# Cross-attention main loop: the mixed query block in two halves, sums and values as separate steps

### What is the reference?

```python
def _L0_xattn_ref(x, cond, Wq, bq, Wkv, bkv, Wp, bp):
    q = (x @ Wq + bq).reshape(1, B * N, H, hd)
    kv = (cond @ Wkv + bkv).reshape(1, -1, 2, H, hd)
    k, v = (kv[:, :, 0], kv[:, :, 1])
    ...
    q = _fq_sym(q, axis=-1)
    k = _fq_sym(k, axis=-1)
    v = _fq_sym(v, axis=2)
    attn = jnp.einsum('bhqd,bhkd->bhqk', q, k)
    attn = jax.nn.softmax(attn.astype(jnp.float32), axis=-1)
    attn = _fq_unsigned(attn, axis=-1)     # s = max/255; round(x / s) * s
    out = jnp.einsum('bhqk,bhkd->bhqd', attn, v)
    return out @ Wp + bp
```

### What was edited?

The mixed product, one matmul over all 128 partitions, becomes two matmuls over 64 partitions each that add into one bank; each stands beside the single product of the other head, as steps "low" and "high". The step "product" is split into "total" (waits for the exponential) and "value" (waits for the rounding), in another order. The place of an exponential is freed by its own rounding and its total; the place of a rounded tile by its value product, for which GpSimd now waits. VectorE's five small steps between pairs and ScalarE's copy of the finished groups move with the order.

```diff
--- before.py
+++ after.py
@@ -452,11 +452,12 @@
 EARLY_PARTS = 4 * SIDE_EARLY
 K_SLOTS, V_SLOTS, ROW_SLOTS = 3, 5, 3
 FIRST_PASS = BLOCKS + LAG
-SIDE_PLACES = {("pair", 2): 4, ("one", 1): 3}
+SIDE_PLACES = {("low", 0): 4, ("pair", 2): 3}
 LATE_SIDE_PLACE = "pair", 0
-FIRST_ORDER = (("pair", 0), ("pair", 2), ("one", 0), ("mixed", 0), ("one", 1))
-ORDER = (("score", 0), ("score", 1), ("pair", 0), ("product", 0), ("one", 0), ("pair", 2), ("score", 2), ("score", 3),
-         ("mixed", 0), ("product", 1), ("one", 1))
+FIRST_ORDER = (("pair", 0), ("low", 0), ("high", 0), ("pair", 2))
+ORDER = (("pair", 0), ("total", 0), ("low", 0), ("score", 0), ("score", 1), ("high", 0), ("total", 1), ("pair", 2),
+         ("score", 2), ("value", 0), ("value", 1), ("score", 3))
+FILLS = "pair", "low", "high"
 
 
 def second(T):
@@ -485,7 +486,7 @@
     scoring, again = T < PAIRS * BLOCKS, 0 <= second(T) < PAIRS * BLOCKS
     sides = side_halves(T)
     for what, i in FIRST_ORDER if T < FIRST_PASS else ORDER:
-        if what in ("pair", "one", "mixed") and scoring or what in ("score", "product") and again:
+        if what in FILLS and scoring or what in ("score", "total", "value") and again:
             yield what, i
         if (what, i) == ("pair", 0) and T % BLOCKS == 1 and 0 < T // BLOCKS <= PAIRS:
             yield "maxima", T // BLOCKS - 1
@@ -504,9 +505,15 @@
     at, n = {}, 0
     for T in range(TIMES):
         for what, i in steps(T):
-            if what in ("pair", "one", "mixed"):
+            if what == "pair":
                 at[what, T, i] = n
-                n += 2 if what == "pair" else 1
+                n += 2
+            elif what == "low":
+                at["one", T, 1], at["mixed", T, 0] = n, n + 1
+                n += 2
+            elif what == "high":
+                at["one", T, 0] = n
+                n += 1
             elif what in ("maxima", "fold") or what == "side" and i >= EARLY_PARTS:
                 at[what, i] = n
                 n += 1
@@ -611,7 +618,7 @@
                    "placed stored vlink vzero v_reduced v_scale v_inv v_times v_int v_steps "
                    "q_load q q_link q_halves q_turned q_out q_stored")
         s = k.sems("c0", "side_w side_l0 side_l1 side_l2 k_given k_taken k_st0 k_st1 k_st2 v_given v_taken v_st0 v_st1 v_st2 v_st3 v_st4 side_ones qx qx_zero q_mixed kx_ones w const "
-                   "given taken placed rows link scored2 exp rounded vlink pv pv_sb tail ctx ctxT ctxT_sb y "
+                   "given taken placed low totals rows link scored2 exp rounded vlink pv pv_sb tail ctx ctxT ctxT_sb y "
                    + NORM_SEMS)
         loaded = [cs["l0"], cs["l1"], cs["l2"]]
         ctx_src = d["ctx_T"].rearrange("(c p) n -> p c n", p=128)
@@ -844,6 +851,8 @@
                 k.clear_sems(pool)
                 for n in range(PAIRS * KT):
                     pool.wait_ge(s["exp"], n + 1)
+                    if n >= SLOTS:
+                        pool.wait_ge(s["pv"], (n - SLOTS) // 2 + 1)
                     nc.gpsimd.tensor_scalar(probs[:, n % SLOTS], expo[:, n % SLOTS], ROUND_AT, 1.0,
                                             ALU.add, ALU.mult).then_inc(s["rounded"], 1)
 
@@ -939,18 +948,28 @@
                     first(T, t, 0, n)
                     first(T, t, 1, n + 1)
 
-                def one_head(T, a):
-                    n = place["one", T, a]
+                def half_mixed(T, a):
+                    pair, at = divmod(T, BLOCKS)
+                    of = slice(64 * a, 64 * a + 64)
+                    return nc.tensor.matmul(ring(place["mixed", T, 0])[:, 0:BLOCK], q_mixed[of, pair, :],
+                                            kx[of, pair % 2, at * BLOCK:(at + 1) * BLOCK],
+                                            start=(a == 0), stop=(a == 1), skip_group_check=True)
+
+                def low_mixed(T):
+                    n = place["one", T, 1]
+                    own, other = ring_before[n], ring_before[n + 1]
+                    if own is not None and (other is None or other < own or taken[own][0] != taken[other][0]):
+                        ring_free(n)
+                    ring_free(n + 1)
+                    half_mixed(T, 0).then_inc(s["low"], 1)
+                    first(T, 1, 1, n)
+
+                def high_mixed(T):
+                    n = place["one", T, 0]
                     ring_free(n)
-                    first(T, 1, a, n)
-
-                def mixed(T):
-                    pair, at = divmod(T, BLOCKS)
-                    n = place["mixed", T, 0]
-                    ring_free(n)
-                    nc.tensor.matmul(ring(n)[:, 0:BLOCK], q_mixed[:, pair, :],
-                                     kx[:, pair % 2, at * BLOCK:(at + 1) * BLOCK],
-                                     start=True, stop=True).then_inc(s["given"], 1)
+                    pe.wait_ge(s["low"], T + 1)
+                    half_mixed(T, 1).then_inc(s["given"], 1)
+                    first(T, 1, 0, n)
 
                 def maxima(pair):
 
@@ -1010,17 +1029,23 @@
                                                 qx[of, pair, :], start=True, stop=True)
                     last.then_inc(s["scored2"], 1)
 
-                def product(b):
+                def total_product(b):
 
                     pair, at = divmod(b, KT // 2)
-                    pe.wait_ge(s["rounded"], 2 * b + 2)
+                    pe.wait_ge(s["exp"], 2 * b + 2)
                     if at == 0 and pair > 0:
                         pe.wait_ge(s["pv_sb"], pair)
                     for g in range(4):
                         n = 2 * b + g // 2
-                        nc.tensor.matmul(ps[32 * g:32 * g + 32, 3, 0:TOKENS], total[:],
-                                         expo[:, n % SLOTS, g % 2, :], start=(at == 0), stop=False,
-                                         skip_group_check=True)
+                        last = nc.tensor.matmul(ps[32 * g:32 * g + 32, 3, 0:TOKENS], total[:],
+                                                expo[:, n % SLOTS, g % 2, :], start=(at == 0), stop=False,
+                                                skip_group_check=True)
+                    last.then_inc(s["totals"], 1)
+
+                def value_product(b):
+
+                    pair, at = divmod(b, KT // 2)
+                    pe.wait_ge(s["rounded"], 2 * b + 2)
                     for g in range(4):
                         n, h = 2 * b + g // 2, 2 * pair + g % 2
                         last = nc.tensor.matmul(ps[32 * g:32 * g + HD, 3, 0:TOKENS],
@@ -1065,24 +1090,27 @@
                     for what, i in steps(T):
                         if what == "pair":
                             both_heads(T, i)
-                        elif what == "one":
-                            one_head(T, i)
-                        elif what == "mixed":
-                            mixed(T)
+                        elif what == "low":
+                            low_mixed(T)
+                        elif what == "high":
+                            high_mixed(T)
                         elif what == "maxima":
                             maxima(i)
                         elif what == "side":
                             side(i)
                         elif what == "score":
                             score(n + i)
-                        elif what == "product" and n // 2 + i >= PRODUCT_LAG:
-                            product(n // 2 + i - PRODUCT_LAG)
+                        elif what == "total" and n // 2 + i >= PRODUCT_LAG:
+                            total_product(n // 2 + i - PRODUCT_LAG)
+                        elif what == "value" and n // 2 + i >= PRODUCT_LAG:
+                            value_product(n // 2 + i - PRODUCT_LAG)
                         elif what == "fold":
                             fold_groups(i)
                     if T < 2:
                         behind(turn, ROUNDS, T + 1, 3)
                 for b in range(PAIRS * KT // 2 - PRODUCT_LAG, PAIRS * KT // 2):
-                    product(b)
+                    total_product(b)
+                    value_product(b)
                 fold_groups(PAIRS - 1)
                 keep_busy(nc, k, ps[:, 7, :], 20)
                 pe.wait_ge(s["ctx"], 1)
@@ -1187,7 +1215,7 @@
                 def last_maximum(pair):
 
                     T = (pair + 1) * BLOCKS - 1
-                    return max(place["mixed", T, 0], place["one", T, 1])
+                    return max(place["mixed", T, 0], place["one", T, 0], place["one", T, 1], place["pair", T, 2] + 1)
 
                 def cut_maxima(pair, step):
 
@@ -1257,18 +1285,20 @@
                         if what == "pair":
                             highest(place["pair", T, i], pair, i, at)
                             highest(place["pair", T, i] + 1, pair, 4 + i, at)
-                        elif what == "one":
-                            highest(place["one", T, i], pair, 1 + 4 * i, at)
-                        elif what == "mixed":
```

(18 more changed lines are left out.)

### What does the profiler show before the change?

The page is one execution under the profiler, slowest core; times in us unless marked ns, Lnnn a source line. Parts: engine busy times, 40 slices in busy tenths (PEclk is TensorE's granted clock), DMA queues, the critical chain, the costliest instruction groups (busy, mean ns, idle before and its releaser), DMA issues. The chain is left out here.

```text
span 1922.7 us, 40905 instructions
## 1 busy us (share of the span) xinstructions
PE 1805.3 (94%) x16285; PEld 960.7 (50%) x16285; DVE 1328.1 (69%) x2305; ACT 1127.5 (59%) x1689; POOL 969.3 (50%) x1021
## 2 busy tenths in 40 slices
PE   7989999989999999999999999999999888888898
PEld 3476888857764333333333333333333456666554
DVE  1353777787767999999999999999701255666622
ACT  2170566647615777777777777777777355555311
POOL 1010455559913878878787887878878210000000
PEclk9999999989999999999999999999999999889999
DMA  6002634367763110111011011100010252244000
GB/s 226 0 2 48 140 113 123 114 171 197 196 193 98 25 33 16 23 25 25 14 25 25 13 26 25 22 17 2 10 42 31 66 165 82 95 161 151 3 0 10
DMA packets 93724, 132.34 MB, mean 69 GB/s; under 512 B 9415, under 2 KB 83243, under 8 KB 93180
## 3 DMA queue, kind: packets, MB, share of 16 engines
q1 hardware_dynamic: 92684, 128.39, 24.4%
q10 hardware_dynamic: 864, 1.51, 0.3%
HBM read 89.78 MB, written 38.55 MB: 67 GB/s over the span
## 5 line engine op out<-in xcount | busy, mean ns | idle before, releaser
L1184 DVE TENSOR_REDUCE c_top<-c_ps 128x1 f32<-128x500 f32 x1344 | 823.5, 670 | 83.1 <-PE c_ps L929 49.1
L847 POOL TENSOR_SCALAR c_values<-c_values 125x896 f16<-125x896 f32 x768 | 721.5, 939 | 243.7 <-ACT c_values L1394 211.1
L1394 ACT ACTIVATE c_values<-c_ps 125x896 f32<-125x896 f32 x768 | 660.7, 915 | 213.6 <-PE c_ps L1009 212.9
L1021 PE MATMUL c_ps<-c_values,c_total 125*32 125x448 f32 x3072 | 369.8, 552 | 1.5 <-POOL c_values L847 1.5
L929 PE MATMUL c_ps<-kx,c_qx 64*128 64x500 f16 x1152 | 308.9, 381 | 7.9 <-DVE c_top L1184 5.0
L1009 PE MATMUL c_ps<-c_qx,kx 64*125 64x448 f16 x1536 | 251.4, 360 | 5.1 <-ACT c_values L1394 4.3
L929 PEld LDWEIGHTS c_ps<-kx,c_qx 64*128 64x128 f16 x1152 | 80.8, 93 | 258.6 <-DVE c_top L1184 211.4
L868 PE MATMUL c_ps<-shared_w,c_rows 128*125 128x256 f32 x768 | 183.2, 381 | 0.0
L868 PEld LDWEIGHTS c_ps<-shared_w,c_rows 128*125 128x125 f32 x768 | 144.9, 189 | 24.1 <-issue 0.2
L1026 PE MATMUL c_ps<-c_values 125*16 125x448 f16 x1536 | 144.0, 353 | 0.0
L1009 PEld LDWEIGHTS c_ps<-c_qx,kx 64*125 64x125 f16 x1536 | 110.8, 135 | 58.8 <-ACT c_values L1394 25.2
(11 more groups left out here) (282 smaller groups left out, 2177.2 us busy)
## 6 DMA issues: line engine op xcount, KB each, us to landing
c_rows<-in_ctx_T SPq DMA_DIRECT2D x96, 250.0 KB, 4.0
kx<-k_parts SPq DMA_DIRECT2D x192, 93.8 KB, 3.6
v<-c_halves SPq DMA_DIRECT2D x96, 132.8 KB
c_v<-v SPq DMA_DIRECT2D x16, 796.9 KB
k_parts<-c_parts SPq DMA_DIRECT2D x48, 250.0 KB, 2.6
k_T<-c_kback SPq DMA_DIRECT2D x48, 250.0 KB, 6.8
c_kT<-k_T SPq DMA_DIRECT2D x16, 750.0 KB
f_wgu<-in_f_Wgu SPq DMA_DIRECT2D x2, 1408.0 KB, 17.3
```

What stands on the lines that cost most here:

```text
L847: nc.gpsimd.tensor_scalar(probs[:, n % SLOTS], expo[:, n % SLOTS], ROUND_AT, 1.0, ALU.add, ALU.mult).then_inc(s["rounded"], 1)
L1021: nc.tensor.matmul(ps[32 * g:32 * g + 32, 3, 0:TOKENS], total[:], expo[:, n % SLOTS, g % 2, :], start=(at == 0), stop=False, skip_group_ch ...
L1184: nc.vector.tensor_reduce(top[:, pair % 2, tile, at:at + 1], ring(n)[:, 0:BLOCK], AX.X, ALU.max)\
L1394: nc.scalar.activation(expo[:, n % SLOTS], ps[0:KP, 4 + 2 * (n % 2):6 + 2 * (n % 2), 0:TOKENS], ACT.Exp, scale=UNSCALE, bias=LN255).then_i ...
```

### How long did it take before?

| | before |
|---|---|
| time, median of 3 runs | 1927.78 us (1919.02 to 1935.38) |
| profiled execution: its own time / span | 1924.43 / 1922.7 us |
| mean granted TensorE clock | 0.981 |
| TensorE (PE) busy | 1805.3 us, 94% |
| VectorE (DVE) busy | 1328.1 us, 69% |
| ScalarE (ACT) busy | 1127.5 us, 59% |
| GpSimd (POOL) busy | 969.3 us, 50% |

### What was expected?

The prediction took neither TensorE nor VectorE as the only limit, with VectorE nearly full and gaps from the ring of three banks. Terms of 33, 5 and 5 us summed to 43 us saved, giving 1885 us, range 1852 to 1922.

### Did it help?

Faster: a run takes 3.0% less time than it did.

| | before | after |
|---|---|---|
| time, median | 1924.62 us (4 runs) | 1868.72 us (4 runs, 1860.81 to 1871.02) |
| ratio, 95% interval | | 0.9698 [0.9669, 0.9727] |
| profiled execution: its own time / span | 1924.43 / 1922.7 us | 1867.82 / 1866.1 us |
| mean granted TensorE clock | 0.981 | 0.985 |
| first cut of a pair's maxima to last reduction of a product (168 blocks, 166 of them with both passes) | 794.7 us, 4.730 a block | 746.9 us, 4.446 a block |

The kernel is 3.0% faster.

The account below looks back on a forecast made before the run.

Parts of the forecast that it names:

- That neither engine is the only limit, and that the ring of three banks ties them together: Both passes together: VectorE nearly full, its gaps of 0.35 us a block from three banks that TensorE fills late.
- That a pass is worth 0.19 us, and the block gains 0.2 us: Blocks with both passes: five matmul passes become four, each worth 0.19 us; 0.2 us a block was taken.
- The term of the sum: The 166 blocks with both passes, at 0.2 us each, save 33 us.
- the estimate of VectorE's 4.3: Blocks with both passes: VectorE's seven reductions of 0.614 us take 4.3 us a block, untouched by the change.
- the prediction's ceiling of 0.35 to 0.4 us: Blocks with both passes: with VectorE's 4.3 us untouched, a block can gain at most 0.35 to 0.4 us.
- 5 us in the first blocks, where the first pass runs alone: The 26 blocks before both passes, where projections also feed TensorE: 0.19 us each, 5 us saved.
- 5 us in the last blocks, from places freed separately: The 26 blocks at the end, VectorE nearly without work: separately freed places may save 5 us.
- The way to the other side: Mixed bank idle from "low" to "high" starves VectorE: 0.15 us a block, 25 us, 1953 us; slower by over 1%: 0.08.
- the sum of 43 us: Whole kernel: 33 us with both passes, 5 us in the first blocks and 5 us in the last.

### Why was the prediction right on the time, and where its steps missed?

The forecast was 1885 us with a range of 1852 to 1922; measured were 1868.72 us against 1924.62 before, ratio 0.9698 [0.9669, 0.9727].

**The main cause.** With both passes running, a block is a sequence of TensorE steps, and the change shortened it from 4.730 to 4.446 us: 47.8 us over 168 blocks, of 56.6 us between the two profiled spans. The shortening comes from the mixed product, the one matmul over all 128 rows. By the starts in the timelines it cost 0.57 us a block in the old order: 0.31 for itself, and 0.26 of waiting until VectorE had reduced the product whose bank it needed. The waiting went with the new order, in which even the whole product no longer waits for VectorE. The product's own time went with the two halves, each of which runs beside the single product of the other head. The new order gives 0.26 us back, since its 64-row matmuls and its values stand in more and smaller groups. That leaves 0.31 us in a block without extra work (4.53 to 4.22); over all 168 blocks the mean is 0.284.

**What the halves are worth in the new order.** With the whole product put back into the changed kernel a block took 4.833 us, 0.387 more; with one more half pass instead, 0.225 more (4.671). So about 0.225 us of it is the pass, and the remaining 0.16 us is what the 128-row matmul costs its neighbours; the split is a difference of two runs, the total is measured. In the trace the single behind the 128-row product starts 0.32 us after it, while two half-row products one behind the other on the same rows start 0.23 us apart (1001.54 and 1001.77 us in the kernel with the extra half pass). The Trainium skill, page TensorEngine Tiling (Array Packing), section Tiling Modes, says that a change of the tiling mode, unlike a change of the tile, drains TensorE. The trace agrees as far as these 0.32 against 0.23 us show it.

**The place of the values matters as much as the halves.** In the new order with the mixed product whole the kernel took 1940.93 us, slower than before. With the halves but the values directly behind the totals it took 1926.01 us, the time of before, because TensorE then waited 17.5 us of 200 for VectorE to free a bank. Each of the two, undone alone, loses the whole gain; they do not add. The halves in the old order were not run.

**That neither engine is the only limit, and that the ring of three banks ties them together.** This step was right in kind. With VectorE's reductions cut from 500 to 400 columns, 0.1 us less for each of seven, the old block fell by 0.11 us, to 4.620: one of the seven lay on the path, the one ahead of the mixed product. The waiting was not sized, though. The 52.0 us of 200 that the weight loads stood idle for VectorE are 1.24 us a block and lay mostly under matmuls in progress, and the matmul rows show only 0.5 us. The starts of the matmuls give 0.26 us a block. The same reading explains why the mixed product cut from 500 to 16 columns in the old order gave only 0.171 us: it got 0.20 us shorter and still waited for the same reduction.

**That a pass is worth 0.19 us, and the block gains 0.2 us.** The pass is about that: 0.225 us with one more half pass. That it came out of two rows of the old trace, 0.73 us for three 64-row matmuls less 0.54 for two, is luck, as the three held a wait for VectorE; with shorter reductions the same three show 0.59. The term of the sum was under-sized, 33 us against 47.8, because two prices were left out: the mixed product with the wait ahead of it cost 0.57 us and not one pass, and the smaller groups of the new order, put at nothing, cost 0.26. That their difference comes near 0.2 is luck. The changed block takes 4.22 us where no extra work falls in it, close to the estimate of VectorE's 4.3, and VectorE is busy 193.0 of 200 us, so little room is left on that side; the prediction's ceiling of 0.35 to 0.4 us held, with 0.284 reached.

**5 us in the first blocks, where the first pass runs alone.** Next to nothing came: the time from the first reduction to the first cut of maxima was 186.1 us before and 185.6 after. TensorE's busy time fell there (183.3 to 175.1 us of 186), and turned at least in part into waits for the context rows from memory. The group of the side projections, after, 430 to 580 us:

```profile
L1009 PEld LDWEIGHTS c_ps<-c_rows,shared_w 128*128 128x128 f32 x269 | 48.8, 189 | 22.5 <-DMA c_rows<-in_ctx_T 11.1 <-issue 6.6
```

Before, the weight loads waited 2.9 us for the same rows, and the matmuls of this group 1.4 us, against 5.9 after.

**5 us in the last blocks, from places freed separately.** From the last reduction to the last exponential it was 119.4 and 118.5 us, 0.9 less. TensorE is shown busy 107.0 of 107 us there. With the old freeing put back the stretch took 118.8 us, 0.3 more, and the whole kernel 1875.87 us against 1868.72, with overlapping intervals.

**The way to the other side**, a mixed bank that lies idle between its halves and starves VectorE, did not show: VectorE's idle time before its reductions fell from 14.9 to 6.9 us of 200.

**What is left open.** The two 5 us terms together brought 1.4 us, and the sum of 43 us met a measured gain of 56 partly through a part that nobody forecast. Behind the last exponential, in code that did not change, the profiled run took 415.1 us against 423.7. In its largest part (161 us against 166) the granted clock was 0.96 against 0.90. Over all eight kernels profiled this part ran from 415.1 to 429.8 us, so it may be chance; it was not tested. Nor was it followed why blocks with extra work gained less than the 0.31 us of the others.

### What carries over to other kernels?

When most matmuls use half of the rows in pairs, a single matmul over all rows costs its own time and a piece of its neighbours'; two accumulating halves, each beside a product of the other half, can be cheaper though they are more instructions. Give the freed time to the right place: between two fills of a short ring of banks there must lie enough other TensorE work for the reducing engine to take the older one. And to see whether TensorE waits, neither the idle time of the weight loader nor the busy share of the matmuls will do (52.0 and 0.5 us of 200 here, where the starts give 0.26 us a block, some 11 us): compare the starts of the same group of matmuls in two places, and look for a start that always follows the end of another engine's instruction.

### What did the runs show of the hardware?

A 128-row matmul of 500 columns between 64-row ones holds TensorE for 0.32 us until the 64-row matmul behind it starts; a 64-row matmul behind another on the same rows starts after 0.23 us, and two on different halves start 0.01 us apart. A pair of 64-row matmuls ahead of a product of 125 rows and 32 columns takes 0.30 us up to that product, ahead of other 64-row matmuls 0.22. From the start of a 64-row matmul of 500 columns to the start of its reduction on VectorE it was 0.42 us, the reduction took 0.68, and the next matmul into that bank started 0.06 us later: 1.16 us from fill to fill. Two dependent parts of one change can each be worth the whole: undoing the halves cost 0.387 us a block, putting the values back behind their totals 0.318, and undoing everything (the kernel before) 0.284.
